# Choosing two experts per token by two successive maxima in a two-layer network on one core

## The diff under test

It replaces the comparison of all pairs by two rounds of: maximum, equal to it, times a priority (8 for expert 0 down to 1 for expert 7), maximum of that, equal to it. Between the rounds 2 is subtracted from the probability of the first choice. The weights are the two maxima themselves, worked out after the counting matmul's operand is written. The counting matrix is minus one from a token's own place on instead of one before it, so that one subtraction goes. Two rounding pairs are merged into one instruction each. The slot's tile and lane, and the row of lane numbers that they are compared with, are held in 16 bits. GpSimd writes two more constants and one table less, and VectorE waits for the constants before the first round. One line of the self-attention only spells the same operand in another way.

```diff
@@ -1040,12 +1040,13 @@
         W2 = sb("w_out_T", [P, E, FC, D])
         s_w2 = sem("w_out")
         pr = sb("probs", [P, NT, E])
-        gt = sb("greater", [P, NT, E, E])
-        eq = sb("equal", [P, NT, E, E])
-        low = sb("lower", [P, E, E])
+        rest = sb("probs_rest", [P, NT, E])
+        eq = sb("equal", [P, 2, NT, E])
+        hot = sb("hot", [P, 2, NT, E])
+        first_e = sb("first_expert", [P, 2, NT])
+        top = sb("top", [P, 2, NT])
+        prio = sb("priority", [P, E])
         mx, den, rden = (sb(n, [P, NT]) for n in ("max", "den", "recip_den"))
-        rank = sb("rank", [P, NT, E])
-        Wt = sb("weights", [P, NT, E])
         picked = sb("picked", [P, 2, NT, E])
         wk = sb("weights_of_choice", [P, 2, NT])
         Mb = sb("chosen", [P, E, NT], BF16)
@@ -1056,12 +1057,14 @@
         lane_i = sb("lane_int", [P, P], I32)
         part_i = sb("partition_int", [P, 1], I32)
         lane = sb("lane", [P, P])
+        lane_b = sb("lane_bf16", [P, P], BF16)
         part_f = sb("partition", [P, 1])
         inc = sb("count", [P, E, NT])
         slot = sb("slot", [P, E, NT])
         ntile, end, start = (sb(n, [P, E]) for n in ("tiles", "tiles_end", "tiles_start"))
         mine = sb("slot_of_choice", [P, 2 * NT])
-        tile_of, lane_of = sb("tile_of_choice", [P, 2 * NT]), sb("lane_of_choice", [P, 2 * NT])
+        tile_f = sb("tile_of_choice_f", [P, 2 * NT])
+        tile_of, lane_of = sb("tile_of_choice", [P, 2 * NT], BF16), sb("lane_of_choice", [P, 2 * NT], BF16)
         Jh = sb("tile_hot", [P, 2 * NT, NS_T], BF16)
         Jv = sb("tile_hot_id", [P, 2 * NT, 2, NS_T], BF16)
         Rh = sb("lane_hot", [P, 2 * NT, P], BF16)
@@ -1088,7 +1091,7 @@
         tot = Rbank[:, P:2 * P]
         cum = Rbank[:, 2 * P:3 * P]
         ids = Rbank[:, 3 * P:3 * P + 2 * NS_T]
-        s_rm, s_dve, s_exp, s_low, s_done = (sem(n) for n in ("logits", "chain", "exp", "lower", "result_stored"))
+        s_rm, s_dve, s_exp, s_done = (sem(n) for n in ("logits", "chain", "exp", "result_stored"))
         s_const, s_ones, s_chosen, s_cnt, s_jv, s_rh, s_id = (
             sem(n) for n in ("constants", "ones", "chosen", "counted", "tile_hot", "lane_hot", "ids"))
         s_src, s_dst, s_ej = (sem(n) for n in ("gather_rows", "scatter_rows", "expert_of_tile"))
@@ -1131,23 +1134,23 @@
         def gpsimd(pool):
             pool.iota(lane_i[:], pattern=[[1, P]], base=0, channel_multiplier=0)
             pool.iota(part_i[:], pattern=[[1, 1]], base=0, channel_multiplier=1).then_inc(s_const, 1)
-            pool.memset(low[:], 1.0).then_inc(s_low, 1)
-            pool.wait_ge(s_low, 1)
-            pool.affine_select(out=low[:], in_=low[:], compare_op=ALU.is_gt, fill=0.0, base=0,
-                               pattern=[[1, E], [-1, E]], channel_multiplier=0).then_inc(s_low, 1)
             pool.memset(before32[:], 1.0).then_inc(s_ones, 1)
             pool.wait_ge(s_ones, 1)
             pool.tensor_copy(ones[:], before32[:]).then_inc(s_ones, 1)
             pool.wait_ge(s_ones, 2)
-            pool.affine_select(out=before32[:], in_=before32[:], compare_op=ALU.is_gt, fill=0.0, base=0,
+            pool.memset(before32[:], 0.0).then_inc(s_ones, 1)
+            pool.wait_ge(s_ones, 3)
+            pool.affine_select(out=before32[:], in_=before32[:], compare_op=ALU.is_gt, fill=-1.0, base=0,
                                pattern=[[1, P]], channel_multiplier=-1).then_inc(s_ones, 1)
-            pool.wait_ge(s_ones, 3)
+            pool.wait_ge(s_ones, 4)
             pool.tensor_copy(before[:], before32[:])
             pool.memset(restart[:], 1.0).then_inc(s_ones, 1)
-            pool.wait_ge(s_ones, 4)
+            pool.wait_ge(s_ones, 5)
             pool.memset(restart[:, :, 0:1], 0.0)
             pool.wait_ge(s_const, 1)
             pool.tensor_copy(lane[:], lane_i[:])
+            pool.tensor_copy(lane_b[:], lane_i[:])
+            pool.tensor_scalar(prio[:], lane_i[:, 0:E], -1.0, float(E), ALU.mult, ALU.add)
             pool.tensor_copy(part_f[:], part_i[:]).then_inc(s_const, 1)
             clear(pool, old)
 
@@ -1266,70 +1269,64 @@
 
         def vector(dve):
             link = chain(dve, s_dve)
-            over = lambda v: v[:, :].rearrange("p (t o) -> p t o", o=1).to_broadcast([P, NT, E])
+            over = lambda v: v.rearrange("p (t o) -> p t o", o=1).to_broadcast([P, NT, E])
             dve.wait_ge(s_rm, 1)
             link(dve.tensor_reduce(mx[:], Rb, AX.X, ALU.max))
-            link(dve.tensor_tensor(pr[:], Rb, over(mx), ALU.subtract))
+            link(dve.tensor_tensor(pr[:], Rb, over(mx[:]), ALU.subtract))
             dve.wait_ge(s_exp, 1)
             link(dve.tensor_reduce(den[:], pr[:], AX.X, ALU.add))
             link(dve.reciprocal(rden[:], den[:]))
-            link(dve.tensor_tensor(pr[:], pr[:], over(rden), ALU.mult))
-
-            one = pr[:, :, :].rearrange("p t (e o) -> p t e o", o=1).to_broadcast([P, NT, E, E])
-            other = pr[:, :, :].rearrange("p t (o j) -> p t o j", o=1).to_broadcast([P, NT, E, E])
-            dve.tensor_tensor(gt[:], other, one, ALU.is_gt)
-            link(dve.tensor_tensor(eq[:], other, one, ALU.is_equal))
-            dve.wait_ge(s_low, 2)
-            link(dve.tensor_tensor(eq[:], eq[:], low[:, :, :].rearrange("p (o e) j -> p o e j", o=1).to_broadcast(
-                [P, NT, E, E]), ALU.mult))
-            link(dve.tensor_tensor(gt[:], gt[:], eq[:], ALU.add))
-            link(dve.tensor_reduce(rank[:], gt[:], AX.X, ALU.add))
-            dve.tensor_scalar(Mb[:], rank[:, :, :].rearrange("p t e -> p e t"), 1.5, None,
-                              ALU.is_lt).then_inc(s_chosen, 1)
-            link(dve.scalar_tensor_tensor(out=Wt[:], in0=rank[:], scalar=1.5, in1=pr[:], op0=ALU.is_lt,
-                                          op1=ALU.mult))
+            link(dve.tensor_tensor(pr[:], pr[:], over(rden[:]), ALU.mult))
+
+            dve.wait_ge(s_const, 2)
+            left = pr
+            for k in range(2):
+                link(dve.tensor_reduce(top[:, k, :], left[:], AX.X, ALU.max))
+                link(dve.tensor_tensor(eq[:, k], left[:], over(top[:, k, :]), ALU.is_equal))
+                link(dve.tensor_tensor(eq[:, k], eq[:, k], prio[:, :].rearrange("p (o e) -> p o e", o=1).to_broadcast(
+                    [P, NT, E]), ALU.mult))
+                link(dve.tensor_reduce(first_e[:, k, :], eq[:, k], AX.X, ALU.max))
+                link(dve.tensor_tensor(hot[:, k], eq[:, k], over(first_e[:, k, :]), ALU.is_equal))
+                if k == 0:
+                    link(dve.scalar_tensor_tensor(out=rest[:], in0=hot[:, 0], scalar=-2.0, in1=pr[:], op0=ALU.mult,
+                                                  op1=ALU.add))
+                    left = rest
+            by_e = lambda v: v.rearrange("p t e -> p e t")
+            dve.tensor_tensor(Mb[:], by_e(hot[:, 0]), by_e(hot[:, 1]), ALU.add).then_inc(s_chosen, 1)
             if gated:
-                link(dve.tensor_reduce(den[:], Wt[:], AX.X, ALU.add))
+                link(dve.tensor_tensor(den[:], top[:, 0, :], top[:, 1, :], ALU.add))
                 link(dve.tensor_scalar(den[:], den[:], float(np.finfo(np.float32).eps), None, ALU.add))
                 link(dve.reciprocal(rden[:], den[:]))
-                link(dve.tensor_tensor(Wt[:], Wt[:], over(rden), ALU.mult))
-            for k in range(2):
-                last = dve.scalar_tensor_tensor(out=picked[:, k], in0=rank[:], scalar=float(k), in1=Wt[:],
-                                                op0=ALU.is_equal, op1=ALU.mult)
-            link(last)
-            link(dve.tensor_reduce(wk[:], picked[:], AX.X, ALU.add))
+                link(dve.tensor_tensor(wk[:], top[:], rden[:, :].rearrange("p (o t) -> p o t", o=1).to_broadcast(
+                    [P, 2, NT]), ALU.mult))
+            else:
+                link(dve.tensor_copy(wk[:], top[:]))
 
             flat = lambda v: v[:, :, :].rearrange("p e t -> p (e t)")
-            dve.wait_ge(s_const, 2)
             dve.wait_ge(s_cnt, 1)
             link(dve.tensor_tensor_scan(flat(inc), flat(restart), tot, 0.0, ALU.mult, ALU.add))
             link(dve.tensor_scalar(ntile[:], inc[:, :, NT - 1], 1.0 / P, 127.0 / 256, ALU.mult, ALU.add))
-            link(dve.tensor_scalar(ntile[:], ntile[:], ROUND, None, ALU.add))
-            link(dve.tensor_scalar(ntile[:], ntile[:], ROUND, None, ALU.subtract))
+            link(dve.tensor_scalar(ntile[:], ntile[:], ROUND, ROUND, ALU.add, ALU.subtract))
             link(dve.tensor_tensor_scan(end[:], restart[:, 0, 1:1 + E], ntile[:], 0.0, ALU.mult, ALU.add))
             link(dve.tensor_tensor(start[:], end[:], ntile[:], ALU.subtract))
-            link(dve.tensor_tensor(flat(inc), flat(inc), tot, ALU.subtract))
             link(dve.tensor_tensor(flat(inc), flat(inc), cum, ALU.add))
             link(dve.scalar_tensor_tensor(out=slot[:], in0=start[:, :].rearrange("p (e o) -> p e o", o=1).to_broadcast(
```

(17 more changed lines are left out.)

## What the kernel has to compute

```python
# L0 ffn
logits = jnp.einsum('bsd,ed->bse', x, router_w)
probs = jax.nn.softmax(logits, axis=-1)
topk_vals, topk_idx = jax.lax.top_k(probs, K)          # K = 2, E = 8
for eid in range(e):
    w = jnp.sum(jnp.where(idx == eid, vals, 0), axis=-1)
    h = jax.nn.gelu(x_flat @ w1[eid].T, approximate=False)
    out = out + w[:, None] * (h @ w2[eid].T)
# L1 ffn: the same with h = relu(x Wg^T) * (x Wu^T), and the two weights divided by their sum plus eps
k_w = k_scores / (k_scores.sum(axis=-1, keepdims=True) + eps)
```

## Baseline

| what | value |
|---|---|
| median of three runs | 1680.36 us (1679.5 to 1681.5) |
| profiled execution, its own time; its span | 1686.9 us; 1685.2 us |
| busy: PE, DVE, ACT, POOL | 80%, 66%, 52%, 51% |
| layer 0: first VectorE instruction of the dispatch to first gather | 379.56 to 404.38 us |
| layer 1: the same | 1500.14 to 1526.05 us |
| layer 1: GpSimd's last constant (L1151) begins; its length | 1495.61 us; 0.19 us |
| layer 1: L1307 and L1308 begin (8 elements wide, one waits for the other) | 1511.59 us; 1511.80 us |
| layer 1: L1311 and L1312 begin (128 elements wide, the same) | 1512.41 us; 1512.73 us |
| DMA in 1500 to 1511 us; in 1511 to 1525 us | 160 GB/s; 0 GB/s |
| granted TensorE clock in 1500 to 1525 us; in 1535 to 1660 us | 0.50; 1.00 |
| granted TensorE clock, 40 slices, in tenths | 8999999675997699999999999876989997557997 |

### One profiled run, no edit

The page is one execution under the profiler, slowest core; times in us unless marked ns, Lnnn a source line. Parts: engine busy times, 40 slices in busy tenths (PEclk is TensorE's granted clock), DMA queues, the critical chain, the costliest instruction groups (busy, mean ns, idle before and its releaser), DMA issues. The chain is left out here.

```text
span 1685.2 us, 28423 instructions
## 1 busy us (share of the span) xinstructions
PE 1352.9 (80%) x8143; PEld 1044.7 (62%) x8146; DVE 1119.1 (66%) x2439; ACT 869.0 (52%) x2065; POOL 853.1 (51%) x972
## 2 busy tenths in 40 slices
PE   5999999583884599999999999775887784637994
PEld 4888988462663499999999999521222233324663
DVE  5767776636335567677677676569999995874444
ACT  4767776441232366667666676565544544721221
POOL 4445554321764466566566566314666663023552
PEclk8999999675997699999999999876989997557997
DMA  3222221321112100000000000100000002020113
GB/s 83 61 62 63 69 63 47 58 84 51 46 44 62 54 19 23 19 20 19 17 21 21 18 18 8 46 0 1 0 1 0 0 0 100 1 75 24 36 39 90
DMA packets 91846, 61.60 MB, mean 37 GB/s; under 512 B 13299, under 2 KB 85881, under 8 KB 91762
## 3 DMA queue, kind: packets, MB, share of 16 engines
q1 hardware_dynamic: 86194, 51.12, 11.2%
q0 software_dynamic: 4992, 9.32, 2.1%
q10 hardware_dynamic: 576, 0.13, 0.0%
HBM read 43.71 MB, written 17.73 MB: 36 GB/s over the span
## 5 line engine op out<-in xcount | busy, mean ns | idle before, releaser
L633 POOL TENSOR_TENSOR x_probs<-x_probs,x_recip_den 128x578 f32<-128x578 f32 (+1 forms) x192 | 213.9, 1114 | 228.2 <-DVE x_recip_den L541 228.2
L1891 POOL TENSOR_TENSOR ss_states_c<-ss_states,ss_c_rows 128x1024 f32<-128x1024 f32 x64 | 151.4, 2366 | 85.8 <-DVE ss_states L1859 77.7
L1809 PE MATMUL ss_y_ps<-ss_states_c,all_ident 128*128 128x512 f32 x256 | 135.2, 653 | 45.0 <-POOL ss_states_c L1891 36.0
L310 PE MATMUL x_probs_T_ps<-all_ident,x_probs 128*96 128x128 f32 (+2 forms) x1152 | 161.1, 277 | 11.6 <-POOL x_probs L633 4.7
L424 ACT ACTIVATE x_probs_T_hi<-x_probs_T_ps 97x768 fp32r<-97x768 f32 x128 | 103.9, 811 | 102.6 <-PE x_probs_T_ps L310 102.6
L560 DVE TENSOR_TENSOR x_probs_T_lo<-x_probs_T_ps,x_probs_T_hi 97x768 fp32r<-97x768 f32 x128 | 122.5, 957 | 49.8 <-ACT x_probs_T_hi L424 47.3
L310 PEld LDWEIGHTS x_probs_T_ps<-all_ident,x_probs 128*96 128x96 f32 (+2 forms) x1152 | 135.7, 138 | 27.0 <-issue 12.2
L1859 DVE TENSOR_TENSOR_SCAN ss_states<-ss_decay,ss_drive 128x1024 f32<-128x1024 f32 x64 | 146.0, 2282 | 0.0
L415 ACT ACTIVATE x_probs<-x_scores,x_neg_max 128x289 f32<-128x289 f32 x256 | 125.8, 500 | 4.5 <-DVE x_neg_max L534 3.0
L275 PE MATMUL x_keys_T_ps<-all_QT,all_M 128*128 (+1 forms) x768 | 110.5, 290 | 13.0 <-PEq L735 6.6
L323 PE MATMUL x_values_ps<-x_probs_T_hi,x_ctx_rows_hi 96*128 96x256 f32 (+1 forms) x384 | 119.1, 310 | 1.2 <-DVE x_probs_T_lo L560 0.8
(11 more groups left out here) (437 smaller groups left out, 3611.9 us busy)
## 6 DMA issues: line engine op xcount, KB each, us to landing
x_ctx_rows<-in_ctx SPq DMA_DIRECT2D x64, 96.0 KB
kv_a<-x_normed_rows SPq DMA_DIRECT2D x64, 96.0 KB
x_ctx_rows<-kv_a SPq DMA_DIRECT2D x64, 96.0 KB
moe1w_w_in_T<-in_moe_w_in_T SPq DMA_DIRECT2D x8, 512.0 KB, 7.3
x_ctx_rows<-in_ctx SPq DMA_DIRECT2D x64, 32.5 KB
kv_b<-x_normed_rows SPq DMA_DIRECT2D x64, 32.5 KB
x_ctx_rows<-kv_b SPq DMA_DIRECT2D x64, 32.5 KB
moe0w_w_in_T<-in_moe_w_in_T SPq DMA_DIRECT2D x8, 256.0 KB, 4.5
```

What stands on the lines that cost most here:

```text
L310: last = pe.transpose(Tp[0:rows[c], o // 512, o % 512:o % 512 + P], Pr[:, par(j), r, cols[c]:cols[c] + rows[c]], w["ident"][:])
L633: pool.tensor_tensor(Pr[:, par(j)], Pr[:, par(j)], RD[:, par(j), :].rearrange("p (r o) -> p r o", o=1).to_broadcast([P, 2, KEYS]), ALU.mul ...
L1809: last = pe.matmul(Yp[:, h, :], w["ident"][:], HC[:, i % 2, h, :], start=(n == 0), stop=(n == NS - 1))
L1891: pool.tensor_tensor(HC[:, i % 2], H[:, i % 2], both(cs[:, i % 2, :]), ALU.mult).then_inc(s_hc, 1)
```

## Measured

Run time went down by 0.51%.

| | before | changed |
|---|---|---|
| median of 20 runs each | 1682.64 us | 1674.60 us |
| lowest and highest run | 1679.50, 1689.68 us | 1667.43, 1684.49 us |
| profiled execution, its span | 1685.2 us | 1670.0 us |
| ratio, with its 95% interval | | 0.9949 (0.9936 to 0.9963) |

By the ratio the change makes the kernel faster by 0.51%, 8.6 us of 1682.64, with an interval of 6.2 to 10.8 us; the two medians themselves are 8.04 us apart. The two profiled executions differ by 15.2 us, and that is more than the change is worth. The dispatch is the part of an expert layer that works out which token goes to which expert, up to the first gather of rows. The next two tables part the spans at four points: the first VectorE instruction and the first gather of each of the two dispatches.

What follows compares the result with a forecast made beforehand. VectorE's chain of waiting instructions alone was taken to set the pace around the change. Savings of 4.1 and 3.3 us down to the scan and 1.5 us after it sum to 8.9 us, giving 1671.5 us, between 1666 and 1674.5.

Steps and rivals of the forecast that it cites:

- That a microsecond of the chain is one of the kernel: Around the dispatches VectorE alone sets the pace; what leaves the chain leaves the kernel, twice.
- Eleven short instructions for five long ones: Expert selection in each layer: eleven linked instructions of 128 elements, 0.32 us each, 3.5 us.
- From the chosen mask to the scan: Each dispatch: 0.9 us to the scan; in layer 1 four weight instructions take about 1.2 us and end last.
- the forecast saving of 7.4 us down to the scan: From probabilities to scan: 8.8 us becomes 4.7 in layer 1, 7.7 becomes 4.4 in layer 0.
- One subtraction less and two roundings merged: Each dispatch: subtraction 0.32 us, two merged roundings 0.21 us each; 0.74 us a layer, 1.5 us for both.
- Nothing for the 16-bit operands: L1332 and two other instructions: priced at nothing; if pairs went through, some 3 us a layer, about 1666 us.
- Constants and weights in time: GpSimd's constants written 6 us before needed, output weights landed before 1511 us; neither takes the saving back.
- The clock as the way to the other side: Between the dispatches: one per cent less TensorE clock gives back 11 us, about 1683 us; chance of slower 0.02.

## Afterwards

### Why the prediction was right, and where a term was off

The forecast was 1671.5 us within 1666 to 1674.5, a saving of 8.9 us from 1680.36. The saving measured is 8.6 us (6.2 to 10.8). Its main cause is that the dispatch of an expert layer is a single chain, nearly all of VectorE instructions that wait for one another, with the gathers waiting at its end, and the change shortens it by 3.81 us in layer 0 and 4.75 us in layer 1, 8.56 us together.

**That a microsecond of the chain is one of the kernel: right.** Doing the two maxima five times instead of once made the dispatches 28.5 us longer and the kernel's median 28.1 us (1702.67 against 1674.60). The stage behind the second dispatch took 159.17 us with five rounds and 159.39 us with one.

**Eleven short instructions for five long ones: right.** The two rounds of maxima are eleven instructions of 128 elements. They were counted at 0.32 us each, 3.5 us, and took 3.57 us, where the comparison of all pairs, five instructions of 1,024 elements, took 6.17 us. With all pairs compared again, the weights worked out behind the dispatch and the rest of the change kept, the dispatches took 23.48 and 23.43 us in place of 21.01 and 21.16, and the kernel 1678.14 us. The two maxima with the mask and weights that come with them are thus 4.7 us of the 8.56, more than half.

**From the chosen mask to the scan: right in kind, a little too good in layer 0.** The mask marks the chosen experts for the counting matmul, and the scan is the first instruction that needs its counts. The stretch between their starts was put at 0.9 us in layer 0 and at 1.2 us in layer 1; it took 1.01 and 1.22 us. The mis-sized term is the mask itself: the sum of two 32-bit operands takes 0.39 us, while the test of one rank took 0.27 us. In the kernel with all pairs, which has the 0.27 us mask, the stretch was 0.90 us. With the 0.07 us a layer of the selection and some rounding, this turns the forecast saving of 7.4 us down to the scan into 7.1 us. In layer 1 the weights are only partly off the chain: the last of four small instructions ends 0.3 us after the counting matmul. The forecast gave these four about 1.2 us; they took 0.92 us, and 1.22 us is what they take together with the mask.

**One subtraction less and two roundings merged: right.** 0.74 us a layer forecast, 0.74 and 0.75 us measured from the scan to the first gather.

**Nothing for the 16-bit operands: right.** With 32-bit operands put back the dispatches stayed at 21.00 and 21.16 us. The reason is the repeated element, which each of these instructions of the kernel has as one of its inputs: in comparisons of 1024 elements added behind the dispatch, a second input that was a 16-bit row read again took 691 ns, and one that was a 16-bit element repeated along the row took 1225 ns. The Trainium skill, "Vector Engine (DVE) Microarchitecture Reference", section 5.1, says the same of both, two elements a cycle for a row read again and one for a repeated element, and the trace agrees: the first comparison was 534 ns shorter than the second.

**Constants and weights in time: right.** In the changed kernel GpSimd's last constant of layer 1 ended at 1485.59 us, 5.9 us before the first maximum began. The kernel with five rounds reached its gathers 28.5 us later in all and the one with all pairs 4.7 us later, just as much as was put in, so no load or constant had been setting the pace.

**The starting point was low.** 1680.36 us was the median of three runs, that of twenty is 1682.64 us. The saving taken from the second would have given 1673.7 us. The low start is most of why 1674.60 us lies 3.1 us above the forecast and 0.1 us past the upper end of its range, while the saving was 0.3 us off; the measured ratio applied to 1680.36 us gives 1671.8 us. The time of 1671.5 us was thus met as a saving and not as a median. The twenty runs of the kernel before lie up to 10 us apart and those of the changed kernel up to 17 us, and a range around a median of three has to allow for that.

**The clock as the way to the other side: did not come.** The fear was that a lower granted TensorE clock between the dispatches would give back some 11 us; that stretch took 1095.15 us after the change and 1095.76 us before, at 0.90 in both. Executions do differ, and the profiled ones differ most in the stretch ahead of the first dispatch, whose instructions are the same in all of them but for a few small constants: 370.96 us at a granted clock of 0.95, 373.29 at 0.94, 376.39 at 0.92, and 379.56 and 379.66 at 0.91. Over the twenty runs of the changed kernel the mean clock was 0.904 in the fastest (1667.43 us) and 0.890 in the slowest (1684.49 us). Each stretch is that of a single execution, and what sets its clock is left open; the medians of the kernels before and after, 8.04 us apart, show no saving beyond the 8.56 us of the dispatches.

### What to carry to other kernels

Where a chain of short dependent instructions stands between two stages, count instructions by the step from start to start (here 0.21 us for 8 elements, 0.32 us for 128, 1.25 us for 1,024), not by the arithmetic: eleven passes over 128 elements took 3.57 us, five over 1,024 took 6.17 us. Work that nothing on the chain reads goes behind the instruction that releases another engine, up to the length of that engine's answer (0.6 us here, from the end of the chosen mask, which TensorE counts, to the scan that needs the counts). Before giving operands 16 bits for speed, look at the innermost step of each: one element repeated along the row forfeited the gain here (1225 ns against 691 ns), and laying that operand out as a full row is what would have to be paid for first; no run here tried that.

### What the runs showed of the hardware

A kernel with four more VectorE instructions of 1,024 elements behind each dispatch (one multiplication and three comparisons, two inputs from SBUF each) had VectorE at work on them from 1517.12 to 1521.04 us in layer 1, while GpSimd issued its first gathers, and these took longer. GpSimd's timeline of that kernel:

```profile
1517.36 1.41 POOL L1159 DMA_INDIRECT moe_rows_gathered<-moe_in,moe_gather_rows  x1 [25.01 <-DVE moe_gather_rows L1342]
1519.07 1.52 POOL L1159 DMA_INDIRECT moe_rows_gathered<-moe_in,moe_gather_rows  x1 [0.30 <-issue]
1520.89 0.96 POOL L1159 DMA_INDIRECT moe_rows_gathered<-moe_in,moe_gather_rows  x1 [0.30 <-issue]
```

and of the changed kernel, where VectorE was idle by then:

```profile
1510.61 1.10 POOL L1159 DMA_INDIRECT moe_rows_gathered<-moe_in,moe_gather_rows  x1 [25.02 <-DVE moe_gather_rows L1342]
1512.02 0.94 POOL L1159 DMA_INDIRECT moe_rows_gathered<-moe_in,moe_gather_rows  x1 [0.31 <-issue]
1513.27 0.94 POOL L1159 DMA_INDIRECT moe_rows_gathered<-moe_in,moe_gather_rows  x1 [0.30 <-issue]
```

The first two issues took 1.41 and 1.52 us against 1.10 and 0.94, and in layer 0 they took 1.50 and 1.37 us against 1.25 and 0.95. So work put behind a chain to get it out of the way can still lengthen the issue of transfers by GpSimd. What that cost the kernel is open: the stages behind the two dispatches took 1098.62 and 159.64 us in this one execution, against 1095.15 and 159.39. The Trainium skill's "GPSIMD Engine Reference", section 1, has the two engines share their interfaces to SBUF, with contention when VectorE's instruction has two inputs there; the lengths agree with that, though only the overlap was seen here and nothing that isolates it. Where all pairs were compared and the short instructions of the weights ran behind the dispatch, the first gather of layer 1 took 1.22 us and the second 0.94.
